# Expert mixture after a graph layer: the last normalisation moved into the experts' stage

**Profiler page.** How to read it: one execution, slowest core, us unless ns; L and a number is a source line. 1 busy time by engine, 2 the same in 40 slices (tenths; PEclk the granted TensorE clock), 3 DMA queues, 4 the chain that set the end, 5 groups by cost and what they waited for, 6 DMA issues and landing times. The chain is left out here.

```text
span 3309.4 us, 37986 instructions
## 1 busy us (share of the span) xinstructions
PE 2430.2 (73%) x10113; PEld 1597.5 (48%) x10113; DVE 2296.6 (69%) x3322; ACT 1456.8 (44%) x3387; POOL 1847.4 (56%) x1620
## 2 busy tenths in 40 slices
PE   7875056728888888888888884689895699999532
PEld 6732023304444444444444442566664588888310
DVE  8777358859999999999999994798984000010466
ACT  2385045635656655565666662345442122322100
POOL 5497622237777777777777773656754211111463
PEclk9888577869999999999999997789886799999655
DMA  5361433456666666666766665223322566565452
GB/s 181 114 242 14 174 106 115 140 179 177 197 196 201 196 194 193 194 193 192 203 197 190 196 193 130 69 88 111 117 85 99 184 209 212 204 213 200 149 161 94
DMA packets 420662, 538.00 MB, mean 163 GB/s; under 512 B 142574, under 2 KB 361337, under 8 KB 409849
## 3 DMA queue, kind: packets, MB, share of 16 engines
q0 software_dynamic: 67152, 221.92, 22.2%
q1 hardware_dynamic: 206858, 167.31, 16.7%
q10 hardware_dynamic: 146576, 147.87, 13.8%
HBM read 305.39 MB, written 231.58 MB: 162 GB/s over the span
## 5 line engine op out<-in xcount | busy, mean ns | idle before, releaser
L1236 POOL DMA_INDIRECT run_pay<-table,run_ids x798 | 959.6, 1203 | 246.9 <-issue 224.4
L1314 PE MATMUL run_ep<-run_pay,run_mask 128*128 128x260 f32 x1568 | 449.9, 406 | 54.7 <-ACTq L1421 54.5
L1571 DVE TENSOR_TENSOR_SCAN run_hh<-run_da,run_dbx 128x898 f32<-128x898 f32 x224 | 453.3, 2024 | 0.0
L1420 ACT ACTIVATE run_ob<-run_ep 128x260 f32<-128x260 f32 x784 | 300.8, 384 | 313.1 <-PE run_ep L1314 274.2
L1304 PE MATMUL run_ys<-run_hc,k_ident 128*128 128x448 f32 x896 | 413.5, 591 | 1.8 <-DVE run_hc L1528 1.8
L1314 PEld LDWEIGHTS run_ep<-run_pay,run_mask 128*128 128x128 f32 x1568 | 285.4, 196 | 225.0 <-issue 147.9
L2404 DVE COPY exp_xT<-exp_tr 128x512 f32<-128x512 f32 x64 | 44.3, 692 | 465.3 <-PE exp_tr L2336 461.6
L1396 ACT ACTIVATE run_da<-run_dt,run_a_neg 128x448 f32 (+1 forms) x450 | 273.1, 654 | 0.0
L1528 DVE TENSOR_TENSOR run_hc<-run_hh,run_cc 128x896 f32<-128x896 f32 x224 | 242.7, 1084 | 16.5 <-PE run_cc L1277 2.7
L1520 DVE TENSOR_TENSOR run_pay<-run_pay,run_wp 128x1792 f32<-128x1792 f32 x112 | 225.7, 2015 | 35.8 <-ACT run_pay L1402 35.8
L1304 PEld LDWEIGHTS run_ys<-run_hc,k_ident 128*128 128x128 f32 x896 | 188.6, 211 | 118.7 <-issue 107.2
(11 more groups left out here) (398 smaller groups left out, 4583.6 us busy)
## 6 DMA issues: line engine op xcount, KB each, us to landing
agg_d<-run_ob ACTq DMA_DIRECT2D x112, 910.0 KB, 4.8
disp_d<-prj_zero SPq DMA_DIRECT2D x16, 1024.0 KB
exp_xt<-disp_d SPq DMA_DIRECT2D x64, 256.0 KB, 6.7
eout_d<-exp_yo ACTq DMA_DIRECT2D x64, 256.0 KB, 2.2
dtu_d<-min_dtu SPq DMA_DIRECT2D x15, 896.0 KB, 3.6
run_pay<-table,run_ids POOLq DMA_INDIRECT x798
szq_d<-min_szq SPq DMA_DIRECT2D x14, 896.0 KB, 4.6
run_szq<-szq_d SPq DMA_DIRECT2D x14, 896.0 KB, 5.8
```

Of the source, the lines that this page charges most:

```text
L1236: pool.indirect_dma_start(pay[:, g % RING, k, :], None, A["table"], bass.IndirectOffsetOnAxis(ids[:, g % GPC, k:k + 1], 0)).then_inc(gat[g ...
L1314: pe.matmul(ep[:, k % EB, 0:ROW], mask[:, g % 2, k, :], pay[:, g % RING, k, :], start=True, stop=True).then_inc(ep_r, 1)
L1420: ch.step(act.activation(ob[:, g % 2, k, :], ep[:, k % EB, 0:ROW], ACT.Copy))
L1571: ch.mark(dve.tensor_tensor_scan(hh[:, q, :, :].rearrange("p a t -> p (a t)"), da[:, q, :, :].rearrange("p a t -> p (a t)"), dbx[:, q, :, ...
```

**Old kernel.**

| what | us |
|---|---|
| median of 3 runs | 3318.41 (3310.62 to 3319.94) |
| the profiled execution's own time | 3311.14 |
| its span in the trace | 3309.4 |
| first transposes of the experts' stage | 2589.88 |
| last expert product ends | 3079.25 |
| busy, share of the span: PE, DVE, ACT, POOL | 73%, 69%, 44%, 56% |

**Computes.**

```python
B, S, H, F, E, K = (8, 512, 256, 512, 16, 2)
...
gate_logits = x @ gate_w + gate_b
topk_vals, topk_idx = jax.lax.top_k(gate_logits, K)
topk_w = jax.nn.softmax(topk_vals, axis=-1)
h = jax.nn.relu(jnp.einsum('bsh,ehf->bsef', x, w1) + b1)
expert_out = jnp.einsum('bsef,efh->bseh', h, w2) + b2
sel = jnp.take_along_axis(expert_out, topk_idx[:, :, :, None], axis=2)
moe = jnp.sum(topk_w[..., None] * sel, axis=2)
y = x + moe
mu = jnp.mean(y, axis=-1, keepdims=True)
var = jnp.var(y, axis=-1, keepdims=True)
return (y - mu) / jnp.sqrt(var + EPS) * gamma + beta
...
x = x + _L0_ffn_ref(_layernorm(x, axis=-1)[None], ...)[0]
```

**Modification.**

`finish` is gone. Its work is put into `experts`, unrolled over the 64 pages: a group of nodes can be gathered once page 7g + 21 is stored, since the pages are filled in the order of the nodes. GpSimd issues a group's 14 gathers four to a page, and VectorE does the group's mixing, statistics, centring and scaling in six portions, one to a page. The second bias comes with the expert's weights, one row of 256 more in each of their 128 rows, and VectorE adds it when it empties the product of the down step (ScalarE emptied it before). SyncE stores the pages, ScalarE the finished groups. The core of the diff:

```diff
-WROW = (2 * D * FF + FF) // P
+WROW = (2 * D * FF + FF) // P + D
...
+        def final_page(g):
+            return GRP * g + GRP + LATE
...
+            def gather(g, part):
+                if part[0] == 0:
...
+                        pool.wait_ge(yw[p], 16 * len(range(p, final_page(g) + 1, 2)))
+                for k, q in part_of(part):
+                    pool.indirect_dma_start(e[:, g % 2, k, q, :], None, A["eout_d"][0:(final_page(g) + 1) * EXT, :], ...)
...
+            for j in range(MT):
+                weights(j)
+                for g in range(NG):
+                    at = j - final_page(g) - AFTER_POOL
+                    if 0 <= at < 4:
+                        gather(g, range(4 * at, min(4 * at + 4, 2 * GRP)))
...
                 def down(t):
                     c.wait(hT_r)
+                    c.wait(op_f)
...
+            def entered(j):
+                dve.wait_ge(tr_r, j + 1)
+                ch.step(dve.tensor_copy(xT[:, j % 2, :, :], tr[:, j % 2, :, :]))
+                dve.sem_inc(xT_r, 1)
+                dve.sem_inc(x_f, 1)
+
+            def left(j):
+                dve.wait_ge(op_r, j + 1)
+                if j > 1:
+                    dve.wait_ge(yw[j % 2], 16 * (j // 2))
+                ch.step(dve.tensor_tensor(yo[:, j % 2, :, :], op[:, j % 2, :, :], w[:, j % SLOTS, O0:O0 + D]..., ALU.add))
+                dve.sem_inc(op_f, 1)
+                dve.sem_inc(w_f, 1)
+                dve.sem_inc(yo_r, 1)
...
+            def finish(g, at):
+                if at == 0:
+                    mixed(g, range(0, 3))
+                if at == 1:
+                    mixed(g, range(3, 5))
+                if at == 2:
+                    mixed(g, range(5, GRP))
+                if at == 3:
+                    carried(g)
+                    statistics(g, 0)
+                    statistics(g, 1)
+                if at == 4:
+                    centred(g, 0)
+                    centred(g, 1)
+                if at == 6:
+                    scaled(g, 0)
+                    scaled(g, 1)
+
+            for j in range(MT):
+                entered(j)
+                if j:
+                    left(j - 1)
+                for g in range(NG):
+                    finish(g, j - final_page(g) - AFTER_DVE)
+            g = NG - 2
+            for at in range(MT - final_page(g) - AFTER_DVE, 7):
+                finish(g, at)
+            left(MT - 1)
+            g = NG - 1
+            carried(g)
+            for h in range(2):
+                mixed(g, PARTS[h])
+                statistics(g, h)
+                centred(g, h)
+            for h in range(2):
+                scaled(g, h)
...
-        phases = [constants, front, mamba_in, graph, experts, finish]
+        phases = [constants, front, mamba_in, graph, experts]
```

More of the change, by code:

```diff
@@ L2282, in experts @@
     SLOTS, TURN = 4, 4
+    LATE = MT - GRP * NG - 1
+    AFTER_POOL, AFTER_DVE, AFTER_OUT = 5, 6, 14
     assert MT % TURN == 0 and TURN % SLOTS == 0 and TURN % 2 == 0
+    assert GRP * P * 2 == GRP * EXT and LATE == (EX * (EXT - 1)) // EXT - 1
     with ExitStack() as ctx:
@@ L2291, in experts @@
         yo = ph.sb("yo", [P, 2, HALVES, D])
+        e = ph.sb("e", [P, 2, GRP, 2, D])
+        xm = ph.sb("xm", [P, 2, GRP, D])
+        x1 = ph.sb("x1", [P, 2, GRP, D])
+        y = ph.sb("y", [P, 2, GRP, D])
+        vec = ph.sb("vec", [P, 2, D])
+        st = ph.sb("st", [P, GRP, 6])
+        mv = ph.sb("mv", [P, GRP, 2])
+        rs = ph.sb("rs", [P, GRP])
         tr = ph.ps("tr", [P, 2, KC, EXT])
@@ L2295, in experts @@
         xl, wg_, yw = ph.sems("xl0 xl1 xl2 xl3"), ph.sems("wg0 wg1 wg2 wg3"), ph.sems("yw0 yw1")
-        x_f, w_f, tr_r, xT_r, hp_r, hT_r, op_r, dch, ach, pch = ph.sems("x_f w_f tr_r xT_r hp_r hT_r op_r dch ach pch")
+        x_f, w_f, tr_r, xT_r, hp_r, hT_r, op_r, op_f, yo_r = ph.sems("x_f w_f tr_r xT_r hp_r hT_r op_r op_f yo_r")
+        cl, in_f, st_r, rs_r, y_r, dch, ach, pch = ph.sems("cl in_f st_r rs_r y_r dch ach pch")
+        eg = [ph.sems(" ".join(f"eg{p}{k}" for k in range(GRP))) for p in range(2)]
@@ L2297, in experts, with group @@
+        xm_l, x1_l, y_w = (ph.sems(f"{n}0 {n}1") for n in ("xm_l", "x1_l", "y_w"))
         block = ph.block()
-        U0, B0, D0 = 0, KC * FF, KC * FF + FC
-        def tile(ap, i, t):
-            return rows(ap)[:, bass.ds((i * TURN + t) * HALVES, HALVES), :]
+        U0, B0, D0, O0 = 0, KC * FF, KC * FF + FC, KC * FF + FC + FC * D
+        tiles = range(GRP)
+        PARTS = [range(0, 4), range(4, GRP)]
+        def final_page(g):
+            return GRP * g + GRP + LATE
+        def group(g):
+            return slice(g * GRP, (g + 1) * GRP)
@@ L2303, in _, with page, load @@
+        def page(ap, j):
+            return rows(ap)[:, j * HALVES:(j + 1) * HALVES, :]
         @block.sync
         def _(sp):
[L2305 to L2310, removed]
+            for j, v in enumerate((A["gamma"], A["beta"])):
+                sp.dma_start(vec[:, j, :], spread(v, D)).then_inc(cl, 16)
+            def load(g):
+                if g > 1:
+                    sp.wait_ge(in_f, g - 1)
+                sp.dma_start(xm[:, g % 2, :, :], rows(A["xm_d"])[:, group(g), :]).then_inc(xm_l[g % 2], 16)
+                sp.dma_start(x1[:, g % 2, :, :], rows(A["x1_d"])[:, group(g), :]).then_inc(x1_l[g % 2], 16)
+            for j in range(MT + 5):
+                if j < MT:
+                    if j >= SLOTS:
+                        sp.wait_ge(x_f, j - SLOTS + 1)
+                    sp.dma_start(xt[:, j % SLOTS, :, :], page(A["disp_d"], j)).then_inc(xl[j % SLOTS], 16)
+                s = j - 5
+                if s >= 0:
+                    sp.wait_ge(yo_r, s + 1)
+                    sp.dma_start(page(A["eout_d"], s), yo[:, s % 2, :, :]).then_inc(yw[s % 2], 16)
+                for g in range(NG):
+                    if j == final_page(g):
+                        load(g)
@@ L2312, in _, with weights @@
         @block.gpsimd
         def _(pool):
-            c = Counted(pool)
             ch = Chain(pool, pch)
[L2316 to L2324, removed]
+            def weights(j):
+                s = j % SLOTS
+                if j >= SLOTS:
+                    pool.wait_ge(w_f, j - SLOTS + 1)
+                ch.step(pool.tensor_copy(ids[:, s:s + 1], K.wrow[:, j:j + 1]))
+                pool.indirect_dma_start(w[:, s, :], None, A["wexp"], bass.IndirectOffsetOnAxis(ids[:, s:s + 1], 0)).then_inc(wg_[s], 16)
@@ new lines, in gather @@
+            def gather(g, part):
+                if part[0] == 0:
+                    if g > 1:
+                        pool.wait_ge(in_f, g - 1)
+                    for p in range(2):
+                        pool.wait_ge(yw[p], 16 * len(range(p, final_page(g) + 1, 2)))
+                for k, q in part_of(part):
+                    pool.indirect_dma_start(e[:, g % 2, k, q, :], None, A["eout_d"][0:(final_page(g) + 1) * EXT, :],
+                                            bass.IndirectOffsetOnAxis(K.pos[:, q, g * GRP + k:g * GRP + k + 1], 0)).then_inc(eg[g % 2][k], 16)
@@ new lines, in part_of, with deviation @@
+            def part_of(part):
+                return [(i // 2, i % 2) for i in part]
+            def deviation(g, h):
+                k = slice(PARTS[h][0], PARTS[h][-1] + 1)
+                pool.wait_ge(st_r, 2 * g + h + 1)
+                inverse_deviation(pool, ch, K, rs[:, k], mv[:, k, 1])
+                pool.sem_inc(rs_r, 1)
+            for j in range(MT):
[4 more added lines that the diff above has]
+                        gather(g, range(4 * at, min(4 * at + 4, 2 * GRP)))
+                    if at == 7:
+                        deviation(g, 0)
+                        deviation(g, 1)
@@ L2326, in _ @@
+            g = NG - 2
+            done = MT - final_page(g) - AFTER_POOL
+            gather(g, range(4 * done, 2 * GRP))
+            deviation(g, 0)
+            deviation(g, 1)
+            gather(NG - 1, range(0, 2 * GRP))
+            deviation(NG - 1, 0)
+            deviation(NG - 1, 1)
         @block.tensor
@@ L2328, in _ @@
             c = Counted(pe)
-            pe.sem_inc(x_f, SLOTS)
+            pe.sem_inc(op_f, 2)
             with pe.Fori(0, MT // TURN) as i:
@@ L2367, in _ @@
         def _(act):
-            c = Counted(act)
             ch = Chain(act, ach)
[L2370 to L2393, removed]
@@ L2394, in _, with store @@
-            for q in range(2):
-                act.wait_ge(yw[q], 16)
+            def store(g):
+                act.wait_ge(y_r, 2 * g + 2)
+                act.dma_start(rows(A["out"][0:(NT - 1) * P, :])[:, group(g), :], y[:, g % 2, :, :]).then_inc(y_w[g % 2], 16)
+            for j in range(MT):
+                act.wait_ge(hp_r, j + 1)
+                for m in range(FC):
+                    ch.mark(act.activation(hT[:, j % 2, m, :], hp[:, j % 2, m, :], ACT.Relu, bias=w[:, j % SLOTS, B0 + m:B0 + m + 1]))
+                ch.wait()
+                act.sem_inc(hT_r, 1)
```

(138 more changed lines are left out.)

**Predicted.** The prediction took TensorE, 98.6% busy at the full granted clock, to bound the experts' stage, with the old finish serial behind it. Its sum was 3318 - 177 + 54 + 64 + 20 = 3279 us, range 3225 to 3330.

**Effect.** Run time stayed within half a per cent, up by 0.48%.

The changed kernel took 3330.92 us, median of 6 runs (3322.95 to 3338.24), beside 3315.09 for the kernel before: a ratio of 1.0048, 95% interval 1.0031 to 1.0065. It is slower by half a per cent, where 3279 was predicted. The profiled execution took 3322.95 us, its span is 3321.2.

A forecast was written before the change was run, and what follows sets the result against it.

The forecast's parts named there:

- 138 us added in the stage: Experts' stage: 54 us for emptying and copying, 64 for the portions, 20 for lost granted clock.
- The tail: From the experts' last product to the end: 53 us stay of the old finish's 230, so 177 go.
- TensorE's wait for the copy: Middle steps of a turn: TensorE waits for VectorE's emptying, portion and copy; 54 us, with portions about 64 more.
- The clock: Experts' stage: longer gaps on TensorE cost some granted clock, say 20 us.
- The strongest way to a slower kernel: Experts' stage: granted clock 0.80, so 482 us of products take 120 more in place of 20; about 3379 us.
- slower, 0.15: Whole kernel: chance 0.15 of slower, beside 0.77 for faster by over 0.3% and 0.08 for within 0.3%.
- More transfers beside the weights: Experts' stage: more transfers run at once, but the DMA share was 0.61; no time was added for them.

**Why the prediction missed: right mechanism, the clock undersized, a queue left out.**

The prediction weighed two large terms: 177 us given back behind the experts' last product, and 138 us added in the stage. It forecast a gain of 39 us; the kernel became 0.48% slower (3330.92 us beside 3315.09).

**The main cause.** VectorE's instructions run in the order of the program. The change has it empty the down products of page j-1, do its portion of the last stage, and only then copy the transposed page j+1, though TensorE has had that page ready since before those down products. TensorE needs the copy for its next step. It waited 131.8 us there, 6.8 before the change, and the gaps cost another 49.5 us through the granted clock: up products at 439 ns in place of 382. With that copy alone moved to the front the kernel took 3192.43 us, 0.9625 of the time before.

**The tail was right.** It was put at 53 us after the last product, where the old last stage took 230; it measured 51.4, and each of its parts came out within 4 us of its forecast, so no errors had to cancel.

**TensorE's wait for the copy was right in kind and nearly in size.** The prediction named the order and gave it 54 us for emptying and copying and 64 for the portions of the last stage's work, 118 in all. The wait measured 125 more than before. Ahead of the first portions a turn of four pages held 3.9 us of it, 0.45 of which was there before the change; over the 16 turns that rate makes 55 us more than before, as forecast, and the other 70 or so came with the portions.

**The clock is the step that failed most.** "Longer gaps will also cost some granted clock, say 20 us" was a guess; it was 49.5 us (283.7 - 234.2 of up products). The gaps could have been added up from the prediction's own terms, emptying, portion and copy, and the trace before had one row with a price: where TensorE waited 3.83 us for weights at the start of the stage, 16 up products took 5.13 us, though it had been idle shortly before that as well.

```profile
2595.92 5.13 PE L2346 MATMUL exp_hp<-exp_xT,exp_w 128*128 128x256 f32 x16 [3.83 <-DMA exp_w<-in_wexp,exp_ids]
```

In the changed kernel a middle step of a turn with a portion mostly holds TensorE for 3.5 to 7.6 us, and the 16 products after each such gap took 5.3 to 6.7 us, against 3.69 after the gaps below 1.8 us; in between, both occur. In one such block of slow products the granted clock was 0.56, in the products right behind it 1.00. The page "TensorE: Matmul & The Clock Gate" of the Trainium skill, section "HAM oscillation — how this bites in real kernels", tells of a kernel that falls to the half clock in every tile's wait and is mended by a denser order; this trace agrees, with 0.81 to 0.86 granted while the portions ran, and 0.99 over the stage once the copy came first and the loads later.

**SyncE's queue was missing from the sum.** The load of a group's rows waits for VectorE to finish the group two before it, 22 us on the mean, in front of page loads and stores that other engines need. TensorE waited 9.5 us for pages through it, and VectorE 32 us for stores. With the load alone put three pages later the kernel took 3314.89 us, 17 less: by its trace those waits were gone, TensorE's wait for the copy was 4 us shorter and the up products took 5 us less, so a part of the two terms above is SyncE's too.

**The sum.** Waits for the copy 125 us, clock 49.5 and pages 9.5 make 184 of the 190.9 us by which the stage grew from its first down product to its last; 7 are left without a named wait. Against the prediction's 138 that is 29 us for the clock, 7 for the waits, 9.5 for SyncE and those 7. The profiled execution was the fastest of its six runs, 8 us below their median.

**The strongest way to a slower kernel**, the granted clock at 0.80 through the whole stage and 3379 us, was the right one to name; it was 0.81 to 0.86, and only from the first portions on. The chance given to slower, 0.15, was too small for a sum whose net gain was a fifth of its terms and whose least known term was a guess.

**What was not the cause.** More transfers beside the weights: with the copy first and the load later the kernel took 3152.94 us (0.9498 of before), at 306 GB/s and a DMA share of 0.87, TensorE 96% busy. The prediction was right to leave this out. The length of VectorE's portions was the smaller part: with them cut to 8 of 256 columns and the order kept the kernel still took 3267.9 us, while the order alone, at full length, brought it to 3192.43.

What stays open: the clock's share was not measured by a run of its own; it is read from the granted clock in the trace and from the length of the up products, which fell to 386 ns where most of the gaps were gone. No run left the emptying of the down products on ScalarE, where it was before, so how much of the wait that move alone brought is not measured.

**What to carry to other kernels.**

When work is moved onto an idle engine, ask not whether it has time but what stands behind the new work in its program: an engine 27% busy can hold the one that sets the time, if the instruction that releases it comes last. Put the instruction whose input is ready and whose result is waited for ahead of every wait that is longer, and the same on a queue that issues transfers: no load with a late condition in front of those that are needed now. Gaps on TensorE are priced twice, as idle time and as slower products behind them.

**What the runs showed of the hardware that was not expected.**

Narrowing a VectorE operation of the last stage's mixing from 256 to 8 columns brought it only from 0.48 to 0.24 us (49 operations, mean 485 and 237 ns).

```profile
L2506 DVE SCALAR_TENSOR_TENSOR exp_y<-exp_e,k_wts,exp_y 128x8 f32<-128x8 f32 x49 | 11.6, 237 | 1.7
```

The page "VectorE: DVE Perf Modes" of the Trainium skill, section "The TRN2 errata — SBUF-src ops pay a fixed extra latency per instruction", says that such operations carry a fixed cost each, which many small tiles pay many times; these runs agree.

Gaps of TensorE of one length did not have one price. In the changed kernel 16 up products took 6.72 us behind a gap of 3.58 us; with the load alone put three pages later they took 3.69 us behind a gap of 3.57 us in the same step:

```profile
2856.04 6.72 PE L2424 MATMUL exp_hp<-exp_xT,exp_w 128*128 128x256 f32 x16 [3.58 <-DVEq L2479]
```

```profile
2868.63 3.69 PE L2424 MATMUL exp_hp<-exp_xT,exp_w 128*128 128x256 f32 x16 [3.57 <-DVEq L2479]
```

With the portions cut to 8 columns slow products followed gaps as short as 1.85 us (16 up products took 5.38 us there), while behind others of 2.0 to 3.1 us they took 3.69.
